# Graph layer pair on one core: another order of the blocks of phases 2 and 3, and another place for each step of a finished row

## The diff under test

The list `BY_ROW_ENDS` has another order: phase 2's rows end 4 to 6 blocks apart (before: 4 to 7), phase 3's, from the second on, all 5 apart. `ACC` and `SUMMED_FOR` follow from it: rows use other accumulators, and a reused one waits for the transpose of another row. The steps' places stood as single constants with fixed gaps; now the table `STEPS` gives each step of phase 2, of phase 3 and of phase 3's last row but one (`LAST - 1`) its own place, as a number of units or as (first, gap between parts), and `step()` looks it up. In phase 3 the moves go from 10, 13, 16, 19 to 13, 18, 23, 28; the scaling from 22, 24 to 33, 38; the addition from 26 to 41; the statistics from 27, 28 to 42, 44; the moments from 29 to 46; the shift from 40 to 60; the norms from 49, 52 to 83, 88; the store from 65 to 100. In phase 2 the moves go from 10, 13, 16, 19 to 14, 19, 24, 29; the addition from 22 to 32; the shift from 36 to 50; the norms from 45, 48 to 56, 60; the split from 50, 51 to 64, 65. No operation and no transfer is added or removed.

```diff
@@ -46,19 +46,21 @@
 
 
 BY_ROW_ENDS = [(2, 0, 4), (2, 1, 4), (2, 0, 5), (2, 1, 5), (2, 0, 6), (2, 0, 7)]
-BY_ROW_ENDS += [(2, 2, 2), (2, 1, 6), (2, 2, 3), (2, 1, 7)] + [(2, 2, J) for J in range(4, 8)]
-BY_ROW_ENDS += [(3, 0, 0)] + [(2, 3, J) for J in range(3, 8)]
-BY_ROW_ENDS += [(3, 1, 0), (3, 0, 1)] + [(2, 4, J) for J in range(4, 8)]
-BY_ROW_ENDS += [(3, 1, 1), (3, 0, 2), (3, 1, 2)] + [(2, 5, J) for J in range(5, 8)]
-BY_ROW_ENDS += [(3, 0, 3), (3, 1, 3), (2, 6, 6), (3, 0, 4), (3, 1, 4), (2, 6, 7)]
-BY_ROW_ENDS += [(3, 2, 0), (3, 2, 1), (3, 2, 2), (3, 0, 5), (3, 1, 5), (2, 7, 7)]
-BY_ROW_ENDS += [(3, 2, J) for J in range(3, 6)] + [(3, 0, 6), (3, 1, 6), (3, 2, 6)]
-BY_ROW_ENDS += [(3, 3, 0), (3, 3, 1), (3, 3, 2), (3, 0, 7)] + [(3, 3, J) for J in range(3, 7)] + [(3, 1, 7)]
-BY_ROW_ENDS += [(3, 4, J) for J in range(4)] + [(3, 2, 7)]
-BY_ROW_ENDS += [(3, 4, 4), (3, 4, 5), (3, 4, 6), (3, 5, 0), (3, 3, 7)]
-BY_ROW_ENDS += [(3, 5, J) for J in range(1, 5)] + [(3, 4, 7), (3, 5, 5), (3, 5, 6)]
-BY_ROW_ENDS += [(3, 6, J) for J in range(3)] + [(3, 5, 7)] + [(3, 6, J) for J in range(3, 8)]
-BY_ROW_ENDS += [(3, 7, J) for J in range(8)]
+BY_ROW_ENDS += [(2, 2, 2), (2, 2, 3), (2, 2, 4), (2, 2, 5), (2, 1, 6), (2, 1, 7)]
+BY_ROW_ENDS += [(2, 3, 3), (2, 3, 4), (2, 3, 5), (2, 3, 6), (2, 2, 6), (2, 2, 7)]
+BY_ROW_ENDS += [(3, 0, 0), (2, 4, 4), (2, 4, 5), (2, 4, 6), (2, 3, 7), (3, 0, 1)]
+BY_ROW_ENDS += [(3, 1, 0), (3, 1, 1), (2, 5, 5), (2, 5, 6), (2, 4, 7), (3, 0, 2)]
+BY_ROW_ENDS += [(3, 1, 2), (2, 6, 6), (3, 0, 3), (2, 5, 7)]
+BY_ROW_ENDS += [(3, 1, 3), (3, 2, 0), (3, 2, 1), (3, 2, 2), (3, 0, 4), (2, 6, 7)]
+BY_ROW_ENDS += [(3, 1, 4), (3, 2, 3), (3, 2, 4), (2, 7, 7), (3, 0, 5)]
+BY_ROW_ENDS += [(3, 1, 5), (3, 2, 5), (3, 3, 0), (3, 3, 1), (3, 3, 2)]
+BY_ROW_ENDS += [(3, 0, 6), (3, 1, 6), (3, 2, 6), (3, 3, 3), (3, 0, 7)]
+BY_ROW_ENDS += [(3, 3, 4), (3, 3, 5), (3, 4, 0), (3, 4, 1), (3, 1, 7)]
+BY_ROW_ENDS += [(3, 3, 6), (3, 4, 2), (3, 4, 3), (3, 4, 4), (3, 2, 7)]
+BY_ROW_ENDS += [(3, 4, 5), (3, 4, 6), (3, 5, 0), (3, 5, 1), (3, 3, 7)]
+BY_ROW_ENDS += [(3, 5, 2), (3, 5, 3), (3, 5, 4), (3, 6, 0), (3, 4, 7)]
+BY_ROW_ENDS += [(3, 5, 5), (3, 5, 6), (3, 6, 1), (3, 6, 2), (3, 5, 7)]
+BY_ROW_ENDS += [(3, 6, J) for J in range(3, 8)] + [(3, 7, J) for J in range(8)]
 
 Unit = namedtuple("Unit", "group phase row chunk u dual wide")
 
@@ -221,8 +223,8 @@
             return acc[q][:, :, :].rearrange("p h (t f) -> p (h t) f", f=P)
 
 
-        ACC = {2: (0, 1, 2, 3, 2, 3, 2, 2), 3: (0, 1, 3, 2, 0, 1, 3, 2)}
-        SUMMED_FOR = {(2, 4): 3, (2, 5): 4, (2, 6): 5, (2, 7): 7, (3, 0): 1, (3, 1): 2, (3, 2): 6, (3, 3): 8}
+        ACC = {2: (0, 1, 2, 3, 1, 3, 1, 1), 3: (0, 2, 3, 1, 0, 2, 3, 1)}
+        SUMMED_FOR = {(2, 4): 2, (2, 5): 4, (2, 6): 5, (2, 7): 7, (3, 0): 1, (3, 1): 3, (3, 2): 6, (3, 3): 8}
 
         def main_of(phase, I):
             if phase == 1:
@@ -315,14 +317,24 @@
 
         COPY, TURN, TAKE = 6, 5, 12
         KEEP, SIDE_SQUARE, SIDE_MOVE, FOLD = 12, 14, 17, 29
-        SQUARED, MOVE = 6, 10
-        SCALE_MSG, ADD = 22, {2: 22, 3: 26}
-        STATS = {kind: (at + 1, at + 2) for kind, at in ADD.items()}
-        MOMENTS = {kind: last + 1 for kind, (_, last) in STATS.items()}
-        SHIFT = {kind: at + 11 for kind, at in MOMENTS.items()}
-        NORM = {kind: at + 9 for kind, at in SHIFT.items()}
-        ROUND, LOWER = NORM[2] + 5, NORM[2] + 6
-        STORE = NORM[3] + 16
+
+
+        STEPS = {2: dict(square=6, move=(14, 5), add=32, stats=(33, 2), moments=37, shift=50, norm=(56, 4), round=64,
+                         lower=65),
+                 3: dict(square=6, move=(13, 5), scale=(33, 5), add=41, stats=(42, 2), moments=46, shift=60,
+                         norm=(83, 5), store=100),
+                 LAST - 1: dict(square=6, move=(12, 4), scale=(27, 3), add=32, stats=(33, 1), moments=35, shift=49,
+                                norm=(56, 3), store=81)}
+
+        def step(phase, n, name, part=0):
+
+            for table in (2,) if phase == 2 else (3, LAST - 1):
+                at = STEPS[table][name]
+                I = due(phase, n, at[0] + part * at[1] if type(at) is tuple else at + part)
+                if I is not None and (phase == 2 or (table == LAST - 1) == (I == LAST - 1)):
+                    return I
+            return None
+
         X_AGAIN = begins[1, 3]
         LAST_HALVES = ends[1, NC - 1] + 32
         lasting_before[LAST_HALVES] = LAST
@@ -373,7 +385,7 @@
                 if n == X_AGAIN:
                     sp.wait_ge(scale_step, NR + 1)
                     sp.dma_start(rows_of(0), x_chunks[0]).then_inc(x_again, 16)
-                c = due(3, n, STORE)
+                c = step(3, n, "store")
                 if c is not None:
                     store(c)
             store(LAST - 1)
@@ -498,7 +510,7 @@
                 r = due(1, n, KEEP)
                 if r:
                     keep_side(r)
-                if due(2, n, SQUARED) == 0:
+                if step(2, n, "square") == 0:
                     keep_first()
                 for k in range(MOVES):
                     r = due(1, n, SIDE_MOVE + k // SQUARES * 3)
@@ -508,34 +520,34 @@
                         done = move(turn[:, :], chunk_of(below, r), k)
                         if k == MOVES - 1:
                             done.then_inc(side_moved, 1)
-                    r = due(2, n, MOVE + k // SQUARES * 3)
+                    r = step(2, n, "move", k // SQUARES)
                     if r is not None:
                         if k == 0:
                             act.wait_ge(squared, norm_no(2, r) + 1)
                         done = move(chunk_of(feats, r), squares[norm_no(2, r) % 2], k)
                         if k == MOVES - 1:
                             done.then_inc(moved, 1)
-                    r = due(3, n, MOVE + k // SQUARES * 3)
+                    r = step(3, n, "move", k // SQUARES)
                     if r is not None:
                         if k == 0:
                             act.wait_ge(squared, norm_no(3, r) + 1)
                         done = move(msgs[r % 2], squares[norm_no(3, r) % 2], k)
                         if k == MOVES - 1:
                             done.then_inc(moved, 1)
-                r = due(3, n, SCALE_MSG)
+                r = step(3, n, "scale")
                 if r is not None:
                     scale_msg(r, range(HALF))
-                r = due(3, n, SCALE_MSG + 2)
+                r = step(3, n, "scale", 1)
                 if r is not None:
                     scale_msg(r, range(HALF, UNITS)).then_inc(msg_scaled, 1)
-                for kind, after in NORM.items():
-                    r = due(kind, n, after)
+                for kind in (2, 3):
+                    r = step(kind, n, "norm")
                     if r is not None:
                         norm_rows(norm_no(kind, r), range(HALF))
-                    r = due(kind, n, after + 3)
+                    r = step(kind, n, "norm", 1)
                     if r is not None:
                         norm_rows(norm_no(kind, r), range(HALF, UNITS)).then_inc(normed, 1)
-                r = due(2, n, ROUND)
+                r = step(2, n, "round")
                 if r is not None:
                     round_x1(r)
             for k in range(len(PARTS)):
@@ -721,35 +733,35 @@
                 if r:
                     fold(r)
                 for kind in (2, 3):
-                    r = due(kind, n, SQUARED)
+                    r = step(kind, n, "square")
                     if r is not None:
                         square(kind, r)
-                r = due(2, n, ADD[2])
+                r = step(2, n, "add")
                 if r is not None:
                     add_below(r)
-                r = due(3, n, ADD[3])
+                r = step(3, n, "add")
                 if r is not None:
                     add_x1(r)
                 for kind in (2, 3):
-                    r = due(kind, n, STATS[kind][0])
+                    r = step(kind, n, "stats")
                     if r is not None:
                         statistics(norm_no(kind, r), range(HALF))
-                    r = due(kind, n, STATS[kind][1])
+                    r = step(kind, n, "stats", 1)
                     if r is not None:
                         statistics(norm_no(kind, r), range(HALF, UNITS)).then_inc(stats_ready, 1)
-                    r = due(kind, n, MOMENTS[kind])
+                    r = step(kind, n, "moments")
                     if r is not None:
                         moments(norm_no(kind, r))
-                    r = due(kind, n, MOMENTS[kind] + 1)
+                    r = step(kind, n, "moments", 1)
                     if r is not None:
                         spread(norm_no(kind, r))
-                    r = due(kind, n, MOMENTS[kind] + 2)
+                    r = step(kind, n, "moments", 2)
                     if r is not None:
                         variance(norm_no(kind, r))
```

(4 more changed lines are left out.)

## What the kernel has to compute

```python
# layer 0
xw    = x @ weight
Vxw   = A @ xw
scale = sum(d_list * filt * d_list, axis=0)
x1    = layernorm(x + A @ (scale[:, None] * Vxw) + bias)
# layer 1
msg     = A.T @ x1
inv_deg = 1.0 / A.sum(axis=0)        # 0 where the sum has no inverse
out     = layernorm(x1 + msg * inv_deg[:, None])
```

## The kernel as it stood

| | before |
|---|---|
| median of 3 runs | 2143.44 us (2142.69 to 2143.67) |
| profiled execution, its own time | 2143.13 us |
| its span in the trace | 2141.1 us |
| TensorE matmul busy | 2117.0 us (99%) |
| VectorE busy | 1733.4 us (81%) |
| ScalarE busy | 1678.8 us (78%) |
| GpSimd busy | 177.2 us (8%) |
| HBM read | 692.85 MB, 326 GB/s over the span |

### Its profile

The page is one execution under the profiler, slowest core; times in us unless marked ns, Lnnn a source line. Parts: engine busy times, 40 slices in busy tenths (PEclk is TensorE's granted clock), DMA queues, the critical chain, the costliest instruction groups (busy, mean ns, idle before and its releaser), DMA issues.

```text
span 2141.1 us, 26122 instructions
## 1 busy us (share of the span) xinstructions
PE 2117.0 (99%) x9352; PEld 1744.0 (81%) x9352; DVE 1733.4 (81%) x1805; ACT 1678.8 (78%) x2549; POOL 177.2 (8%) x24
## 2 busy tenths in 40 slices
PE   8999999999999999999999999999999999999998
PEld 6888888888888888888888877888888888777886
DVE  7988787767675765776759889999999888888987
ACT  7887777776574754866658988989988889999996
POOL 0000000000000000000000222220122022222012
PEclk9999999999999999999999999999999999999999
DMA  9999787887776766788879999999999999999996
GB/s 386 409 409 371 254 312 249 281 292 235 264 258 207 239 219 196 260 277 270 274 242 387 387 370 351 384 389 386 387 388 381 391 386 392 381 380 380 398 391 240
DMA packets 199537, 698.78 MB, mean 326 GB/s; under 512 B 20720, under 2 KB 38512, under 8 KB 192368
## 3 DMA queue, kind: packets, MB, share of 16 engines
q1 hardware_dynamic: 198832, 696.86, 89.7%
q10 hardware_dynamic: 576, 0.26, 0.0%
HBM read 692.85 MB, written 4.19 MB: 326 GB/s over the span
## 4 chain that ended last, share of the span: by engine, by line
PE 90%; issue 3%; DVE 3%; ACT 2%; POOL 1%; DMA 0%; SPq 0%; POOLq 0%; ACTq 0%; DVEq 0%
PE acc L811 90%; DVE raw_r L709 2%; ACT hi L491 1%; POOL rstd L400 1%; PE acc L780 1%; DVE stats L619 0%; DMA raw<-AT 0%; ACT feats L456 0%; ACT w_hi L465 0%; DVE below L614 0%; PE acc L865 0%; ACT below L471 0%; DVE below L609 0%; PE acc L868 0%; DVE turn L602 0%
## 5 line engine op out<-in xcount | busy, mean ns | idle before, releaser
L709 DVE TENSOR_TENSOR raw_r<-raw,hi 128x1024 fp32r<-128x1024 f32 x1312 | 1530.2, 1219 | 198.9 <-ACT hi L491 116.6
L491 ACT ACTIVATE hi<-raw 128x1024 fp32r<-128x1024 f32 x800 | 808.6, 1053 | 137.4 <-PE acc L811 53.6
L488 ACT ACTIVATE hi<-raw 128x1024 fp32r<-128x1024 f32 x512 | 535.5, 1049 | 53.4 <-DMA raw<-AT 34.2
L811 PE MATMUL acc<-raw_r,feats_r 128*128 128x512 f32 x1704 | 528.0, 391 | 4.5 <-DVE raw_r L709 4.4
L811 PE MATMUL acc<-hi,feats_r 128*128 128x512 f32 x1704 | 525.3, 389 | 2.0 <-ACT hi L491 2.0
L811 PE MATMUL acc<-hi,y_r 128*128 128x512 f32 x1704 | 525.0, 389 | 0.0
L811 PE MATMUL acc<-hi,w_hi_r 128*128 128x512 f32 x1360 | 393.9, 391 | 8.9 <-ACT hi L488 8.9
L811 PE MATMUL acc<-raw_r,w_hi_r 128*128 128x512 f32 x1360 | 392.4, 390 | 0.0
L811 PE MATMUL acc<-hi,w_lo_r 128*128 128x512 f32 x1360 | 392.3, 390 | 0.0
L811 PEld LDWEIGHTS acc<-raw_r,feats_r 128*128 128x128 f32 x1704 | 317.0, 188 | 80.6 <-DVE raw_r L709 16.8
L811 PEld LDWEIGHTS acc<-hi,feats_r 128*128 128x128 f32 x1704 | 319.6, 188 | 69.5 <-ACT hi L491 2.8
(11 more groups left out here) (72 smaller groups left out, 389.9 us busy)
## 6 DMA issues: line engine op xcount, KB each, us to landing
raw<-AT SPq DMA_DIRECT2D x690, 512.0 KB, 5.0
raw<-A SPq DMA_DIRECT2D x512, 512.0 KB, 5.3
raw<-AT SPq DMA_DIRECT2D x55, 1024.0 KB, 10.5
feats<-x SPq DMA_DIRECT2D x16, 256.0 KB, 10.7
out<-below SPq DMA_DIRECT2D x7, 512.0 KB, 6.5
below<-x SPq DMA_DIRECT2D x1, 512.0 KB, 7.2
out<-below SPq DMA_DIRECT2D x2, 256.0 KB, 2.3
below<-d ACTq DMA_DIRECT2D x1, 96.0 KB, 4.4
```

The lines of the kernel that those rows point to most:

```text
L488: act.activation(slot(hi, n, HI_RING), slot(raw, n, RAW_RING), ACT.Copy, accum_out=deg_parts[:, unit.row, at:at + 1]).then_inc(hi_ready, 1)
L491: act.activation(slot(hi, n, HI_RING), slot(raw, n, RAW_RING), ACT.Copy).then_inc(hi_ready, 1)
L709: dve.tensor_tensor(slot(lo, n, RAW_RING), slot(raw, n, RAW_RING), slot(hi, n, HI_RING).bitcast(F32), ALU.subtract).then_inc(lo_ready, 1)
L811: done = pe.matmul(acc[into][:, h, :], w, tile[:, h * BANK:(h + 1) * BANK], start=start, stop=False, skip_group_check=True)
```

## Measured

New time over old: 0.993, so faster.

| | before | after |
|---|---|---|
| median | 2143.22 us (2142.69 to 2143.67, 4 runs) | 2128.14 us (2127.69 to 2129.1, 4 runs) |
| ratio | | 0.993, 95% interval 0.9913 to 0.9948 |
| span in the trace | 2141.1 us | 2126.1 us |
| TensorE matmul busy | 2117.0 us | 2108.9 us |
| VectorE, ScalarE busy | 1733.4, 1678.8 us | 1735.2, 1679.4 us |

The kernel is 15.1 us (0.7%) faster; VectorE and ScalarE are busy as long as before. On the order one figure has to be put right: before, phase 2's rows ended 4, 4, 6, 6, 6, 6 and 6 blocks apart, so 4 to 6 and not up to 7; now they end 6, 6, 5, 6, 5, 6 and 4 apart. Between the ends of rows (3, 0) and (3, 6) a single gap differs, six blocks before the end of row (3, 5) where there are now five.

What follows compares the result with a forecast made beforehand. TensorE was taken as the limit whenever fed, with about 15 us lost to starved stretches; a rest of 3 us stays, so 2143.4 - 12 = 2131.4 us. Predicted 2131.5 us, range 2127.5 to 2140.

Steps and rivals of the forecast that it cites:

- TensorE is the limit when fed: Where the change acts: TensorE bounds the time whenever fed, 0.226 us a matmul, 1.354 us a unit of six.
- about 15 us were lost: Phases 2 and 3: weight loads wait 16.8 us for VectorE's subtraction, so about 15 us are to be had.
- the late 8 us: Later loss, 4.1 us of it between 1900 and 2000 us: most of the 8 us was expected back.
- the rest of 3 us: Loss expected to stay, since ScalarE and VectorE have only 2 us of slack a row.
- the early 7 us: 1200 to 1300 us, 31 matmuls fewer: nearly all 7.0 us back, since the first rows now end six blocks apart.
- ScalarE's bunching as the cause: Around each row's end: ScalarE's norms, moves and scaling lie close together; VectorE waits 6.9 us over two rows for roundings.
- VectorE's wait for GpSimd: Before the shift: VectorE waits 3.1 us over two rows for GpSimd, named as part of the cause.
- the 14 instead of 11 units between moments and shift: With this later shift and ScalarE's steps five units apart, the queue before TensorE should seldom run dry.
- The way in which it could have been slower: Both engines, at 96% of a row's time, fall behind: 1 us more for each of eight rows, 2152 us; slower 0.06.

## Review

### Why the prediction was right, and where its reasons were not

**The time, the size and the direction.** 2131.5 us was forecast, in a range from 2127.5 to 2140, and 2128.14 us measured. That TensorE is the limit when fed, and that about 15 us were lost because it was not always fed, held to a few tenths: 67 matmuls of 0.226 us were missing between 1200 and 2100 us, 15.1 us, and the time fell by 15.1 us. That it wanted for VectorE's subtractions holds for the late 8 us; of its waits between 1180 and 1300 us 4.8 us ended with ScalarE's rounding and 7.4 us with VectorE's subtraction.

**The term that was mis-sized** is the rest of 3 us that was to stay because ScalarE and VectorE have only about 2 us of slack in a row's 54.2 us. Nothing stayed: after the change the trace has no wait of TensorE from 1180 to 2110 us. By the lead of VectorE over TensorE is meant here the time from the end of a unit's subtraction to the start of TensorE's product with its result. An average load of 96% did no harm where no unevenness was deeper than this lead, which in the kernel after never falls below 4.2 us between the ends of rows (3, 0) and (3, 6), and in phase 2 not below 0.8 us. There is another reading of such regular gaps: the Trainium skill, "Perfetto Trace Analysis", Optimization Strategy, says that consistent bubbles on the engine that should be saturated can mean too little buffer space. Here they went with rings of unchanged size; longer rings were not tried.

**The step that failed: which part does what.** The prediction put the early 7 us down to rows that end four blocks apart and left it to the new order. With the old order and the new places the kernel took 2128.6 us: that order does next to no harm with these places. With the new order and the old places it took 2142.0 us, with the early loss gone and 13.6 us lost from 1600 us on instead of 8. So the early loss needs both the short spacing and the old places, and either half of the change cures it; but the order alone buys nothing that is clear of the noise, and the places alone bring the gain but for 0.4 us, within the noise as well.

**ScalarE's bunching as the cause** was only a part of it. With ScalarE's phase 3 steps bunched again and all else new, the kernel took 2128.0 us, no slower than the changed one. With VectorE's addition, statistics, moments and shift moved back to where they stood in the cycle of a row, it took 2128.1 us. With both, 2135.4 us. The main cause of the measured outcome is therefore that before, ScalarE's bunch (norms, moves and scaling, 9 to 24 units behind a row's end) and VectorE's group (addition to moments, 26 to 31, and the shift at 40, where it waited 1.5 us for GpSimd) lay next to each other. The lead of VectorE over TensorE dipped under the first and, not yet made good, dipped again under the second, down to 0.1 us at 20 to 30 units behind each of the rows (3, 1) to (3, 4), and once more at the shift, from 2.2 to 0.8 us for the rows (3, 1) to (3, 3). In the changed kernel VectorE's group stands at 1 to 8 units of the 40, ScalarE's steps are five units apart, and in phase 3 the lead stays above 4 us up to the end of row (3, 6). Shown by taking it apart are 7.3 us of the 15.1, in phase 3. Some 7 us more were lost in phase 2 and are given back by phase 2's places alone; whether it is the same coincidence there was not taken apart. There ScalarE had also stood 4.0 us for a transpose before its moves.

**VectorE's wait for GpSimd** was named as part of the cause (1.5 us a row). With the shift three units earlier the wait grew from 9.8 to 16.8 us and the time stayed, 2127.8 us. It is not part of it as long as there is a lead. At a lead near zero its price stays open: the kernel of 2135.4 us had five such waits in phase 3, 7.7 us in all, and a kernel meant to take them away, with the shift three units later, took 2135.0 us and still had five, since GpSimd's call lasted 15.0 us there instead of 11.6. So the 14 instead of 11 units between moments and shift, on which the prediction counted, do not by themselves take the wait away: the changed kernel has 9.8 us of it left.

**The way in which it could have been slower**, the two engines falling behind in a steady spacing of five blocks (1 us for each of eight rows, which adds up to 2151.4 us and not to the 2152 given), is real with other places: with both groups bunched and adjacent the lead fell from row to row (4.3, 3.0, 0.6, 0.1 us), and with ScalarE's steps bunched alone it still fell from 4.8 to 0.6 us in six rows. The new places stop that: 4.4, 4.8, 4.2, 4.6, 4.3 us.

### What to carry to other kernels

Where two engines in a row feed a third through rings, look at the lead over the fed engine through one period, not at busy shares or at sums of idle time: extra work of the first engine and extra work of the second cost nothing here while each dip was smaller than the lead, and cost 7.3 us where the second began before the first had been made good. Undo such a change in parts and also in pairs, since each part alone can look free. Count the matmuls of equal stretches: in the trace of the kernel before, the missing ones, times the pace of a full stretch, come to 15.1 us, the most that better feeding could give there and what this change gave.

### What the runs showed that was not expected

A bunch that leaves the time as it is can still use up the lead: the kernel with ScalarE's steps bunched had 0.6 us of it left in the last rows, at the same time as one with 4.3 us. A test of the same places over more rows could come out otherwise.

More idle time of VectorE went with a faster kernel: 9.4 us before the subtractions of 84 units where it had been 6.9 us.

GpSimd's power has no fixed duration. In the kernels with both groups adjacent its call lasted 11.6 us with the shift 11 units behind the moments and 15.0 us with 14 units, in each of five rows, and ended 1.5 us after VectorE had stopped to wait for it. Elsewhere in phase 3 of the same kernels it took 4.8 us.
